# Four zero-padded value planes and a reordered attention loop, in a cross-attention and mixture-of-experts kernel

### What is the reference?

```python
xn = layernorm(x)
q, k, v = heads(xn @ W_Q), heads(ctx @ W_K), heads(ctx @ W_V)
q, k = xpos(q), xpos(k, downscale=True)         # x * cos + swap_pairs(x) * sin
ret = (q @ k.T * decay) @ v                     # per head, no softmax
ret = (ret - mean(ret)) / sqrt(var(ret) + eps)  # per head
x = x + (ret * silu(xn @ g_w.T + g_b)) @ out_w.T + out_b
y = layernorm(x)
scores = softmax(y @ Wg + bg)                   # 8 experts, the best one is taken
x = x + max(scores) * expert(argmax(scores), y) # silu(y @ W1 + b1) @ W2 + b2
```

### What does the change do?

The values go into four zero-padded planes of 8 columns per head group instead of two of 16. Each product then has its final place and TensorE accumulates over the planes; the products become twice as many matmuls with 64 columns instead of 128, and one ScalarE copy takes the result out of PSUM in place of a ScalarE copy and a VectorE addition. The loop is reordered: queries and keys of unit 2 are projected before the first scores; gate and values of a unit are projected in the unit itself and no longer one ahead; the gate's bias and its silu come one unit later; GpSimd adds queries before keys and squares behind the loop; VectorE rotates the queries of unit 2 in the first round; the two small routing matmuls go to PSUM space that the head sum used. The expert weights are loaded behind the last pair swap, and the first x tiles behind the third pieces of x and context.

```diff
--- before.py
+++ after.py
@@ -51,11 +51,11 @@
 EPS = 1e-5


-STRIPS = 2
+STRIPS = 4
 SW = GH * HD // STRIPS

...
@@ -272,9 +272,9 @@
             load_ctx(1)
             load_xT(1)
             sp.dma_start(wat[:, 4:7, :], w_attn[:, 4:7, :]).then_inc(late_w_in, 16)
-            load_x(0)
             load_xT(2)
             load_ctx(2)
+            load_x(0)
             load_x(1)
             load_xT(3)
             load_ctx(3)
@@ -291,10 +291,11 @@
             swap_pairs(3)
             sp.dma_start(cst[:, EARLY_CONSTS:BEFORE_IDENT], consts[:, EARLY_CONSTS:BEFORE_IDENT]).then_inc(late_consts_in, 16)
             sp.dma_start(to_x1[:, 0:D], consts[:, BEFORE_IDENT:CONST_WIDTH]).then_inc(late_consts_in, 16)
-            part = EXPERTS * HIDDEN // 4
             for m in range(4, UNITS):
                 swap_pairs(m)
-                cols = slice(part * (m - 4), part * (m - 3))
+            part = EXPERTS * HIDDEN // 4
+            for c in range(4):
+                cols = slice(part * c, part * c + part)
                 sp.dma_start(w1_all[:, cols], w1[:, cols]).then_inc(expert_w_in, 16)
                 sp.dma_start(w2_all[:, cols], w2[:, cols]).then_inc(expert_w_in, 16)
             sp.dma_start(b1_all[:, :], b1).then_inc(expert_w_in, 16)
@@ -343,10 +344,7 @@
             def add_gate_bias(m):
                 if m == 0:
                     pool.wait_ge(gate_bias_in, 16)
-                if m < UNITS - 1:
-                    pool.wait_ge(gv_copied, m + 1)
-                else:
-                    pool.wait_ge(last_gate_copied, 1)
+                pool.wait_ge(gv_copied, m + 1)
                 pool.tensor_tensor(gate[:, 2 * m:2 * m + 2, :], gate[:, 2 * m:2 * m + 2, :],
                                    gate_bias[:, :].unsqueeze(1).broadcast_to([P, 2, D]), ALU.add).then_inc(gate_biased, 1)

@@ -392,22 +390,24 @@
             add_q(1)
             roots(0)
             for m in range(UNITS - 2):
+                if m >= 1:
+                    add_gate_bias(m - 1)
+                if m in (1, 3, 5):
+                    roots((m + 1) // 2)
                 multiply_k(m + 2)
+                add_q(m + 2)
                 add_k(m + 2)
-                add_q(m + 2)
-                if m % 2 == 0:
-                    roots(m // 2 + 1)
-                if m == 0:
-                    add_gate_bias(0)
-                add_gate_bias(m + 1)
-                if m in (3, 5):
-                    square((m - 3) // 2)
+            for m in range(UNITS - 3, UNITS - 1):
+                add_gate_bias(m)
+            square(0)
+            square(1)
             add_gate_bias(UNITS - 1)
+            square(2)
             add_out_bias(2)
-            square(2)
-            add_out_bias(3)
             for g in range(4):
                 scale_gate(g)
+                if g == 0:
+                    add_out_bias(3)
             for g in range(len(PARTS)):
                 normalise2(g)

...
@@ -449,7 +448,7 @@
                 if GH - 1 in planes or m == 0:
                     last.then_inc(qh_done, 1)

-            def copy_values(m):
+            def copy_values(m, bank):
                 if m < 2:
                     act.wait_ge(strips_zeroed, 2)
                 else:
@@ -458,7 +457,7 @@
                 into = strips[m % 2][:, :].rearrange("k (s w) -> k s w", s=STRIPS)[:, :, 0:UNIT]
                 return nc.scalar.activation(
                     into.rearrange("k s (r f) -> k s r f", f=Q)[:, :, :, 0:SW],
-                    bank_y[:, UNIT:2 * UNIT].rearrange("k (r s f) -> k s r f", s=STRIPS, f=SW), ACT.Copy
+                    bank[:, UNIT:2 * UNIT].rearrange("k (r s f) -> k s r f", s=STRIPS, f=SW), ACT.Copy
                     ).then_inc(values_copied, 1)

             def copy_gate(m, bank):
@@ -480,12 +479,10 @@
                     act.wait_ge(q_rotated, m - SWAPS + 1)
                 nc.scalar.activation(qk[m % SWAPS][:, 0, :], bank_x, ACT.Copy).then_inc(qk_copied, 1)

-            def even_heads(m):
+            def copy_ret(m):
                 act.wait_ge(av_done, 2 * m + 2)
-                if m >= 1:
-                    act.wait_ge(ret_done, m)
-                nc.scalar.activation(ret_sum[:, :].rearrange("p (b n) -> p b n", b=2), product_banks[:, :, 0:P],
-                                     ACT.Copy, scale=head_parity[:, 0:1]).then_inc(even_done, 1)
+                nc.scalar.activation(retT[:, m * UNIT:m * UNIT + UNIT].rearrange("p (b n) -> p b n", b=2),
+                                     product_banks[:, :, 0:P], ACT.Copy).then_inc(ret_done, 1)

             def square_unit(m):
                 cols = slice(UNIT * m, UNIT * m + UNIT)
@@ -517,42 +514,51 @@
             act.wait_ge(rotary_in, 16)
             split_q(0, range(GH // 2))
             act.wait_ge(wgv_done, 1)
-            nc.scalar.activation(wgv_centred[:, :, :], bank_x[:, 0:UNIT].rearrange("p (s f) -> p s f", s=2), ACT.Copy
+            nc.scalar.activation(wgv_centred[:, :, :], bank_y[:, 0:UNIT].rearrange("p (s f) -> p s f", s=2), ACT.Copy
                                  ).then_inc(wgv_copied, 1)
+            copy_qk(2)
             split_q(1, range(GH - 1))
-            copy_values(0)
-            copy_qk(2)
+            copy_values(0, bank_y)
             split_q(1, range(GH - 1, GH))
+            copy_qk(3)
             copy_gate(0, bank_y).then_inc(gv_copied, 1)
-            for m in range(UNITS - 1):
-                if m >= 1:
-                    split_q(m + 1, range(GH // 2))
-                    even_heads(m - 1)
-                    split_q(m + 1, range(GH // 2, GH - 1))
+            for m in range(1, UNITS - 1):
+                split_q(m + 1, range(GH // 2))
+                if m == UNITS - 3:
+                    act.wait_ge(w_route_done, 1)
+                    act.wait_ge(av_done, 2 * m)
+                    nc.scalar.activation(to_x1[:, D:WIDE], product_banks[:, 0, UNIT:UNIT + EXPERTS], ACT.Copy
+                                         ).then_inc(w_route_copied, 1)
+                if m == UNITS - 2:
+                    act.wait_ge(out_route_done, 1)
+                    act.wait_ge(av_done, 2 * m)
+                    nc.scalar.activation(out_wide[:, D:WIDE], product_banks[:, 0, UNIT:UNIT + EXPERTS], ACT.Copy
+                                         ).then_inc(out_route_copied, 1)
+                copy_ret(m - 1)
+                if m <= UNITS - 3:
+                    copy_values(m, bank_y)
+                else:
+                    copy_values(UNITS - 1, bank_y)
+                split_q(m + 1, range(GH // 2, GH))
                 if m + 3 < UNITS:
                     copy_qk(m + 3)
-                if m >= 1:
-                    split_q(m + 1, range(GH - 1, GH))
-                if m < UNITS - 2:
-                    copy_values(m + 1)
-                    copy_gate(m + 1, bank_y).then_inc(gv_copied, 1)
+                if m <= UNITS - 3:
+                    copy_gate(m, bank_y).then_inc(gv_copied, 1)
                 else:
-                    copy_values(m + 1)
-                    nc.scalar.activation(out_wide[:, D:WIDE], bank_y[:, 0:EXPERTS], ACT.Copy).then_inc(gv_copied, 1)
+                    copy_gate(UNITS - 1, bank_y).then_inc(gv_copied, 1)
                 if m == UNITS - 3:
-                    act.wait_ge(last_gate_projected, 1)
-                    copy_gate(UNITS - 1, bank_x)
-                    nc.scalar.activation(to_x1[:, D:WIDE], bank_x[:, UNIT:UNIT + EXPERTS], ACT.Copy
-                                         ).then_inc(last_gate_copied, 1)
-                close_gate(m)
+                    copy_values(UNITS - 2, bank_x)
+                    copy_gate(UNITS - 2, bank_x).then_inc(gv_copied, 1)
+                close_gate(m - 1)
+            close_gate(UNITS - 2)
+            copy_ret(UNITS - 2)
             close_gate(UNITS - 1)
             nc.scalar.activation(unused[:, 1:2], warm[:, 0:1], ACT.Sqrt)
             head_roots(0)
-            even_heads(UNITS - 2)
             head_roots(1)
             square_unit(UNITS - 2)
             head_roots(2)
-            even_heads(UNITS - 1)
+            copy_ret(UNITS - 1)
             square_unit(UNITS - 1)
             act.wait_ge(late_consts_in, 32)
             nc.scalar.activation(before_ones[:, 0, :], const("before"), ACT.Copy).then_inc(converted, 1)
...
@@ -668,13 +673,6 @@
                     score_banks[:, :, UNIT * j:UNIT * j + UNIT].rearrange("p r (g i) -> p r g i", i=SEQ),
                     const("causal").unsqueeze(1).unsqueeze(1).broadcast_to([P, GROUPS, GH, SEQ]), ALU.mult
                     ).then_inc(sim_done, 1)
-
-            def odd_heads(m):
-                dve.wait_ge(even_done, m + 1)
-                nc.vector.scalar_tensor_tensor(
-                    out=retT[:, m * UNIT:m * UNIT + UNIT].rearrange("p (b n) -> p b n", b=2),
-                    in0=product_banks[:, :, P:2 * P], scalar=head_parity[:, 1:2],
```

(79 more changed lines are left out.)

### Where does the old version spend its time?

How to read it: one execution, slowest core, us unless ns; L and a number is a source line. 1 busy time by engine, 2 the same in 40 slices (tenths; PEclk the granted TensorE clock), 3 DMA queues, 4 the chain that set the end, 5 groups by cost and what they waited for, 6 DMA issues and landing times.

```text
span 142.7 us, 4389 instructions
## 1 busy us (share of the span) xinstructions
PE 114.2 (80%) x1427; PEld 93.3 (65%) x1428; DVE 88.3 (62%) x262; ACT 70.3 (49%) x215; POOL 82.8 (58%) x102
## 2 busy tenths in 40 slices
PE   6987970999975869799970179899999999999820
PEld 2775750577755554699940033489999999999720
DVE  0199352798897883745998996355666665555310
ACT  2236606769675693634373300066555556666600
POOL 3065279649959996631099005787785555455550
PEclk9999997589999995959998555799999999999995
DMA  4999450457868300000028911343343111111110
GB/s 107 309 307 344 124 152 20 142 230 268 301 259 303 148 0 0 5 0 0 5 82 285 240 4 27 87 113 97 101 108 89 39 37 41 39 37 41 39 37 0
DMA packets 13317, 16.30 MB, mean 114 GB/s; under 512 B 3952, under 2 KB 9840, under 8 KB 13296
## 3 DMA queue, kind: packets, MB, share of 16 engines
q1 hardware_dynamic: 11440, 12.38, 27.1%
q0 software_dynamic: 1280, 3.22, 8.0%
q10 hardware_dynamic: 576, 0.43, 1.1%
HBM read 11.23 MB, written 3.22 MB: 101 GB/s over the span
## 4 chain that ended last, share of the span: by engine, by line
PE 58%; DVE 17%; POOL 10%; issue 9%; ACT 2%; ACTq 0%; POOLq 0%; DVEq 0%
PE product_banks L1197 14%; PE bank_y L1189 8%; PE score_banks L1189 7%; PE bank_y L941 6%; PE score_banks L997 4%; PE product_banks L1016 4%; POOL k_parts L324 3%; DVE stats L735 2%; POOL k_sum L335 2%; DVE sim L666 2%; DVE in_lane L850 2%; PE score_banks L1061 2%; POOL gate L350 2%; PE bank_x L1033 1%; PE score_banks L1175 1%
## 5 line engine op out<-in xcount | busy, mean ns | idle before, releaser
L1197 PE MATMUL product_banks<-w_all,squares 128*128 x184 | 24.8, 278 | 0.7 <-ACT squares L589 0.7
L419 POOL DMA_INDIRECT got_rows<-token_rows,indices x16 | 17.0, 1064 | 12.8 <-DVE indices L862 8.2
L424 POOL DMA_INDIRECT out<-got_rows,indices x16 | 16.5, 1032 | 13.4 <-DVE got_rows L912 13.4
L589 ACT ACTIVATE squares<-bank_y,b_all 128x128 f32<-128x128 f32 x48 | 13.7, 368 | 21.1 <-PE bank_y L1189 21.1
L666 DVE TENSOR_TENSOR sim<-score_banks,cst 128x1024 f32<-128x1024 f32 x16 | 19.3, 1213 | 6.9 <-PE score_banks L997 6.9
L1197 PEld LDWEIGHTS product_banks<-w_all,squares 128*128 128x128 f32 x184 | 22.3, 191 | 0.9 <-issue 0.9
L447 ACT ACTIVATE q_heads<-q_sum,cst 128x256 f32<-128x256 f32 x30 | 13.9, 499 | 10.7 <-POOL q_sum L341 10.7
L1016 PE MATMUL product_banks<-sim,strips 64*32 64x128 f32 x512 | 12.0, 301 | 8.8 <-issue 4.7
L912 DVE SCALAR_TENSOR_TENSOR got_rows<-product_banks,got_rows 128x128 f32 x23 | 8.1, 351 | 15.1 <-PE product_banks L1197 15.1
L589 ACT ACTIVATE squares<-score_banks,b_all 128x128 f32<-128x128 f32 x44 | 12.6, 368 | 8.1 <-PE score_banks L1189 8.1
L1016 PEld LDWEIGHTS product_banks<-sim,strips 64*32 64x32 f32 x512 | 7.3, 115 | 13.6 <-issue 13.2
(11 more groups left out here) (158 smaller groups left out, 214.1 us busy)
## 6 DMA issues: line engine op xcount, KB each, us to landing
w_all<-in_w SPq DMA_DIRECT2D x8, 512.0 KB, 4.3
rows<-rows SPq DMA_DIRECT2D x12, 128.0 KB, 2.3
token_rows<-rows SPq DMA_DIRECT2D x3, 512.0 KB, 3.5
x_all<-in_x SPq DMA_DIRECT2D x4, 256.0 KB, 6.8
xT<-in_x_t SPq DMA_DIRECT2D x3, 256.0 KB, 7.0
ctxT<-in_ctx SPq DMA_DIRECT2D x3, 256.0 KB, 6.6
b_all<-in_b SPq DMA_DIRECT2D x1, 512.0 KB, 6.5
token_rows<-rows SPq DMA_DIRECT2D x2, 256.0 KB, 3.9
```

The costliest lines, as they stand in the source:

```text
L419: pool.indirect_dma_start(out=got_rows[:, t, :], out_offset=None, in_=token_rows[:, :], in_offset=bass.IndirectOffsetOnAxis(ap=indices[:, ...
L424: pool.indirect_dma_start(out=out[:, :], out_offset=bass.IndirectOffsetOnAxis(ap=indices[:, t:t + 1], axis=0), in_=got_rows[:, t, D:2 * D] ...
L589: last = nc.scalar.activation(hiddenT[r][:, c, :], h_bank[:, P * c:P * c + P], ACT.Silu, bias=b1_all[:, bass.ds((v & (EXPERTS - 1)) * HC + ...
L1197: last = mm(y_banks[r][:, 0:D], hiddenT[r][:, c, :], w2_all[:, bass.ds(experts[i] * (HC * D) + c * D, D)], start=(c == 0), stop=(c == HC - 1))
```

### How fast was the old version?

| what | value |
|---|---|
| median of 3 runs | 143.76 us (143.56 to 144.44) |
| profiled execution | 144.57 us, span 142.7 us |
| TensorE matmul busy (PE) | 114.2 us, 80% |
| TensorE weight load busy (PEld) | 93.3 us, 65% |
| VectorE busy (DVE) | 88.3 us, 62% |
| GpSimd busy (POOL) | 82.8 us, 58% |
| ScalarE busy (ACT) | 70.3 us, 49% |
| DMA | 16.30 MB, mean 114 GB/s |

### What was predicted before the run?

The prediction took hand-overs in the attention loop's chain of waits, not TensorE or VectorE work, as the bound; -5.5 - 2.5 + 1.0 = -7.0 us gave 136.8 us, 8 times in 10 between 133.0 and 141.0.

### Did it help?

Change in run time: +2.7%.

The changed kernel takes 147.68 us (median of 4 runs, 146.25 to 148.23); the kernel before, run beside it, 144.1 us (143.56 to 146.91). The ratio is 1.0267, 95% interval 1.0188 to 1.0346: slower. The profiled execution took 148.23 us, its span is 146.4 us.

A forecast was written before the change was run, and what follows sets the result against it.

The forecast's parts named there:

- Products of four planes take 0.8 us a call, bounds 0.6 to 1.2.: Attention loop, products matmuls on TensorE: 64 instructions of 64 columns estimated at 0.8 us, bounds 0.6 to 1.2.
- The way to the slower side: Loop products: 19 ns issue per matmul adds 1.2 us per unit; TensorE bounds; about 145.5 us; slower by over 1%: 0.07.
- The expert weights behind the last swap take a delay from the swaps, and nothing else.: Loop's pair swaps: they no longer queue behind megabytes of weights; part of the 2.5 us expected from faster units.
- The third scores start at 20.5 us instead of 26.00.: Loop start: later gate closing and earlier projection of the first swapped pairs bring the third scores forward, 5.5 us gained.
- The waiting of ScalarE for the gate bias, 5.45 us: First gate closing, waiting for GpSimd's bias addition; closing gates one unit later was to help gain 5.5 us at the start.
- Then 5.1 us per unit.: Loop after the third scores: 5.1 us per unit instead of 5.6 over five units, 2.5 us gained.
- The last products cost 0.5 us more.: End of the attention loop: the last products take 0.5 us more, a loss counted in the sum.
- The first x tiles, loaded later, hold VectorE 0.5 us.: First x tiles: their later loading may hold VectorE 0.5 us, a loss counted in the sum.

### Why was the prediction wrong?

The prediction said 136.8 us (133.0 to 141.0); the kernel takes 147.68 us, 2.7% more than before.

**The main cause.** The four planes double the products matmuls from 512 to 1,024 instructions, each with a weight load of its own, and TensorE's instructions are brought by DMA in packets of 16,384 bytes, one for each block of 256 (12 packets before, 16 after). In the changed kernel TensorE entered a block every 3.9 us, a 1.34 us stop included (entries at 24.86 and 44.49 us, five blocks apart). The packet of the next block mostly started 0.9 to 1.7 us after the block before was entered, took 0.9 to 1.4 us to move, and TensorE could go on 1.3 to 1.4 us later: 3.1 to 4.5 us. That leaves no margin even on a nearly idle DMA: the block entered at 32.99 us was used up in 2.35 us, and at 35.34 us TensorE stood 1.34 us in a window (32 to 38 us) whose DMA share is 0.15. With the expert weights flowing (0.85 to 1.01 of the DMA) the packet started 4.3 to 4.5 us after the block before was entered, and TensorE stood 4.21 us. In all it stood 8.72 us in four stops, each a multiple of 256 instructions from the next, and the loop's last products ended at 64.77 us instead of 60.27.

Two planes in the same order and with the same loads took 139.68 us with one stop of 0.69 us, and the last products ended at 56.33 us. With 512 more matmul instructions of 8 columns, whose results nobody reads, and their weight loads put into that kernel it took 149.7 us, with stops at the same counts again (the kernel before took 143.13 and 144.81 us beside them), and the last products ended at 64.55 us. That pair of runs shows the cause: it is the number of instructions. By TensorE's own time the stops are the larger part, 8.72 us; the longer products calls, sixteen at 0.79 us instead of 0.60, add 3.0 us at full clock. No run parts the two exactly. That the longest stop costs time was shown with the instructions left as they are: holding the expert weights back to the loop's end cut it from 4.21 to 0.69 us, and the ratio to the kernel before fell from 1.0267 to 0.9946.

The Trainium skill, page "Runtime: NRT & Kernel Launch", section "Instruction fetch mechanics", states that instructions are refilled in blocks of 16 KiB or 256 instructions, and this trace agrees, with packets of 16,384 bytes and stops at multiples of 256. The same section says: "The cost of crossing a 16 KiB boundary is one DMA tail-bump, mostly hidden." Here TensorE stood 8.72 us at four of them, and the measurement decides.

**Step by step.**

- *Products of four planes take 0.8 us a call, bounds 0.6 to 1.2.* The size is right, 0.79 us. The term had TensorE's time for its instructions and put the time to bring them at nothing. This is the step that failed: the doubled instructions cost 8.72 us of stops, more than the whole forecast gain of 7.0 us.
- *The way to the slower side: a small matmul costs 19 ns of issue whatever its columns, and the time is 145.5 us.* The time was near by luck, and the mechanism wrong: 64 matmul instructions took 0.79 us, 12 ns each. What TensorE lacked was instructions, not issue time. Nor does this rival's sum come out: it had over 6.3 us per unit, but its own figures (4.7 us per unit at 0.8 us a call, two calls, 1.2 us each) give 5.5 us.
- *The expert weights behind the last swap take a delay from the swaps, and nothing else.* Half right. In the kernel before, this move alone took 144.19 us against 143.13 us, no difference that can be shown. With four planes the flood of weights does harm: held back to the loop's end, they let the changed kernel run at 0.9946 of the time before instead of 1.0267. Whether four parts between the swaps would have done less harm in the new order, no run shows. With two planes, where one stop of 0.69 us was at stake, holding them back showed no gain (0.9853 against 0.9821). So, as far as these runs show, the weights need the many instructions to do harm; the reverse does not hold, since four planes alone, with the weights in four parts as before, took 149.19 us (1.0487, interval 1.0101 to 1.0872).
- *The third scores start at 20.5 us instead of 26.00.* They started at 23.71, which is 2.3 us gained and not 5.5. A stop of 2.41 us at 16.62 us is the smaller part: with two planes, where it is missing, they started at 22.94. The other part is the swapped pairs, as far as the traces show: their DMA was issued 2.26 us sooner, yet GpSimd got them at 17.26 us where it had been 16.97, with the input loads in the DMA (share 1.05 from 10 to 14 us, 0.64 from 14 to 20). Projecting earlier brought the pairs no sooner; that they stood behind the loads is the likely reason, and no run took the loads away. The waiting of ScalarE for the gate bias, 5.45 us, did vanish as forecast.
- *Then 5.1 us per unit.* From the third scores to the seventh, at 45.03 us, it was 5.33 us with the 1.34 us stop in it: close. The next unit took 9.77 us, with the 4.21 us stop.
- *The last products cost 0.5 us more.* From the eighth scores to the end of the products it took 9.97 us instead of 6.44. The clock counts here: it was 0.54 in the 6 us from 51 us on, behind the long stop. A part is the order itself, which puts the variances of the first heads between the last scores and the last products: with two planes in the same order this stretch, 48.10 to 56.33 us, took 8.2 us. So the other explanation, that the loss lies in the new order's tail, had up to about 2 us, a small part beside the stops.
- *The first x tiles, loaded later, hold VectorE 0.5 us.* Right in size and by luck: its first mask started at 12.38 us instead of 11.90, but its statistics of those tiles ended at 12.02 us against 11.99. The mask waited for the first scores, which started at 11.15 us instead of 10.34, behind the projection of unit 2 that the new order puts there.

What stays open: how much the order and the loads gain on their own. With two planes the ratio is 0.9821, and no change at all lies within its interval, 0.9555 to 1.0088; with the weights held back as well it is 0.9853, and the interval, 0.974 to 0.9967, shows a gain, of at most 2.6%. Either ratio stands for less than 3 us, so even without the stops the forecast gain of 7.0 us was too large.

### What carries over to other kernels?

Count an engine's instructions where a stretch gets denser, and not only its busy time: in the loop of this kernel a block of 256 TensorE instructions mostly took 3.1 to 4.5 us to be brought, longer behind a flood of loads, and a stretch that used one up faster paid for it in stops. In a trace such a stop is called "issue", as other waits are too; it lies in the middle of a run of equal instructions and recurs at whole blocks, and the packets on the instruction queue show it directly. A change that halves the size of many small matmuls and doubles their number should be weighed against the work it spares elsewhere (here a VectorE addition of 0.46 us per unit), and a flood of loads is best kept away from the densest stretch of instructions.

### What did the runs show of the hardware that was not expected?

- Instruction packets wait when data fills the DMA. Beside the expert weights a packet started 3.8 to 6.6 us after the block before it was entered (six packets in the four kernels that loaded them in the loop in one go). In the changed kernel one of them started 4.26 us after; the packet of the same block started 0.95 us after with the weights held back.
- With little else on the DMA a packet started mostly within 2.1 us of that entry, but five in the loops of these kernels took 3.5 to 7.8 us at a DMA share of 0.00 to 0.25. With the weights held back one such packet (4.75 us, share 0.15) cost TensorE a stop of 1.53 us. What held these packets stays open.
- Between the landing of a block and the next instruction lay 1.3 to 1.4 us, in all four stops of the changed kernel.
- A late packet costs only what the block doesn't cover: with two planes a packet that started 6.44 us after the block before was entered cost a stop of 0.69 us, for that block lasted 7.9 us; with four planes one that started 4.26 us after cost 4.21 us.
